# Last layer of a two-layer decoder: three stages one behind the other, or one block that takes them batch by batch

**Profile.** How to read it: one execution, slowest core, us unless ns; L and a number is a source line. 1 busy time by engine, 2 the same in 40 slices (tenths; PEclk the granted TensorE clock), 3 DMA queues, 4 the chain that set the end, 5 groups by cost and what they waited for, 6 DMA issues and landing times. The chain is left out here.

```text
span 927.5 us, 14693 instructions
## 1 busy us (share of the span) xinstructions
PE 702.8 (76%) x4937; PEld 418.3 (45%) x4979; DVE 722.2 (78%) x1562; ACT 463.1 (50%) x538; POOL 322.1 (35%) x224
## 2 busy tenths in 40 slices
PE   5999998656767766667666757999998977949653
PEld 4677766541333333233233335556564543626312
DVE  2878779858999999999999935668687839546397
ACT  5134141536888888788788851323231311123471
POOL 4002202302777877677767771000000011110002
PEclk9999898787788788887779767999999967979797
DMA  8100003002555565455555544300000000000001
GB/s 207 65 25 1 1 1 106 8 1 48 112 105 103 104 111 104 95 102 105 100 102 102 102 70 168 117 1 0 1 0 1 1 0 1 0 0 1 1 0 46
DMA packets 153560, 51.39 MB, mean 55 GB/s; under 512 B 137662, under 2 KB 152602, under 8 KB 153498
## 3 DMA queue, kind: packets, MB, share of 16 engines
q1 hardware_dynamic: 152954, 50.11, 25.4%
q10 hardware_dynamic: 544, 0.52, 0.2%
HBM read 16.01 MB, written 1.05 MB: 18 GB/s over the span
## 5 line engine op out<-in xcount | busy, mean ns | idle before, releaser
L1238 DVE TENSOR_SCALAR_CACHE_REDUCE att_sc<-att_pS 128x1024 f32<-128x1024 f32 x256 | 310.0, 1215 | 5.1 <-ACT att_pr L1295 4.6
L1295 ACT ACTIVATE att_pr<-att_sc,att_nb,sq_all 128x2048 uint8<-128x2048 f32 x128 | 268.0, 2094 | 52.7 <-DVE att_nb L1250 52.7
L1176 POOL CAST att_pt<-att_pk 128x2048 bf16<-128x2048 uint8 x128 | 242.1, 1893 | 116.3 <-DMA att_pk<-att_pr 113.4
L1198 PE MATMUL att_pS<-kT,qT 128*128 128x512 bf16 x470 | 182.8, 471 | 101.5 <-DVE att_sc L1238 91.3
L1198 PEld LDWEIGHTS att_pS<-kT,qT 128*128 (+1 forms) x512 | 30.8, 101 | 183.1 <-issue 124.4
L1209 PEld LDWEIGHTS att_pO<-V,att_pt 128*128 128x128 bf16 x2048 | 75.9, 101 | 53.9 <-issue 28.3
L1486 POOL TENSOR_SCALAR rstd<-mv 128x2 f32<-128x2 f32 (+1 forms) x22 | 5.5, 249 | 268.1 <-DVE mv L1478 268.1
L1209 PE MATMUL att_pO<-V,att_pt 128*128 128x16 bf16 x2048 | 73.6, 172 | 8.7 <-POOL att_pt L1176 8.7
L1717 ACT ACTIVATE moe_h<-moe_pU,bcol 128x512 f32<-128x512 f32 x32 | 22.0, 687 | 93.0 <-PE moe_pU L1637 93.0
L1637 PE MATMUL moe_pU<-moe_xT,wup 128*128 128x512 f32 x128 | 62.6, 615 | 0.0
L1660 PE MATMUL moe_pE<-wdn,moe_hh 128*128 128x256 f32 x192 | 46.4, 385 | 1.6 <-DVE moe_xt L1805 1.6
(11 more groups left out here) (288 smaller groups left out, 1211.9 us busy)
## 6 DMA issues: line engine op xcount, KB each, us to landing
wdn<-in_ctx SPq DMA_DIRECT2D x4, 512.0 KB, 4.2
att_pk<-att_pr SPq DMA_TRANSPOSE x128, 3.1
ffn_wf<-in_L_ffn_w_gating SPq DMA_DIRECT2D x2, 1024.0 KB, 6.1
mem<-in_ctx SPq DMA_DIRECT2D x4, 512.0 KB, 9.3
ffn_wf<-in_L_ffn_w_linear SPq DMA_DIRECT2D x1, 1024.0 KB, 9.6
out<-X SPq DMA_DIRECT2D x4, 256.0 KB, 2.1
X<-in_x SPq DMA_DIRECT2D x1, 768.0 KB, 10.2
wup<-in_L_ffn_Wup SPq DMA_DIRECT2D x2, 384.0 KB
```

The lines of the kernel that those rows point to most:

```text
L1176: nc.gpsimd.tensor_copy(pt[:, r, :].rearrange("p (j b q) -> p j b q", b=2, q=P), pk[:, r, :, :].bitcast(U8).rearrange("p j (q b) -> p j b ...
L1198: last = nc.tensor.matmul(pS[:, half, n * 512:(n + 1) * 512], qT[:, h, bass.ds((2 * i + c) * P, P)], kT[:, h // 2, k0:k0 + 512], start=Tru ...
L1238: nc.vector.tensor_scalar(sc[:, r, half * HK:(half + 1) * HK], pS[:, half, :], 1.0, None, ALU.mult, ALU.max, accum_out=mx[:, r, half:half ...
L1295: nc.scalar.activation(pr[:, r, :], sc[:, r, :], ACT.Exp, bias=nb[:, r:r + 1], scale=sq[:, bass.ds(gu, 1)], accum_out=den[:, c, h:h + 1]). ...
```

**Old kernel.**

| | before |
|---|---|
| device time, median of 3 runs | 932.59 us (929.59 to 932.95) |
| the profiled execution | 929.18 us, span 927.5 us |
| TensorE matmul busy | 702.8 us (76%) |
| VectorE (DVE) busy | 722.2 us (78%) |
| ScalarE (ACT) busy | 463.1 us (50%) |
| GpSimd (POOL) busy | 322.1 us (35%) |

**Task.**

```python
def _L1_attn_ref(x, time_mix_k, time_mix_r, Wk, Wr, Wv, time_decay, ln_gamma, ln_beta):
    xx = jnp.concatenate([x[:, 1:2, :], x[:, :-1, :]], axis=1) - x
    k = jnp.einsum('btc,hc->bth', x + xx * time_mix_k, Wk)       # HIDDEN = 352
    r = jnp.einsum('btc,hc->bth', x + xx * time_mix_r, Wr)
    w = jnp.exp(-jnp.exp(time_decay))
    def step(state, kr):
        k_t, r_t = kr
        state = state * w + jax.nn.relu(k_t)
        return (state, state * r_t)
...
    out = jnp.einsum('bth,ch->btc', out, Wv)
    # layer norm with ln_gamma and ln_beta
...
def _L1_xattn_ref(hidden_states, memory_tokens, memory_mask):
    scores = jnp.einsum('bsd,bmd->bsm', hidden_states, memory_tokens) * scale
    attn = jax.nn.softmax(jnp.where(memory_mask[:, None, :], scores, neg_inf), axis=-1)
    readout = jnp.einsum('bsm,bmd->bsd', attn, memory_tokens)
...
def _L1_ffn_ref(x, w_gating, w_linear):
    # _qdot: both factors rounded to e4m3, the product in bf16; HIDDEN = 1024
    activations = jax.nn.gelu(_qdot(x, w_gating[0])) * _qdot(x, w_gating[1])
    return _qdot(activations, w_linear)
...
    x = _layernorm(x + _L1_attn_ref(x, ...))
    x = _layernorm(x + _L1_xattn_ref(x, ctx_2048, mask_BxS2_bk0))
    x = _layernorm(x + _L1_ffn_ref(x, L1_ffn_w_gating, L1_ffn_w_linear))
```

**Change tried.** The calls of the three blocks give way to one block, `last_layer`. A slot holds batch s of the time mix, batch s - 1 of the memory read and batch s - 2 of the feed forward, so that four batches take six slots. In each slot every engine runs pieces of the three stages in a fixed order. Tiles are one batch wide: a projection has 256 columns where it had 512, the scan runs over the three thirds of one batch (768 columns) where it ran over one third of four (1024), and a feed-forward piece on ScalarE is 512 wide, two hidden pieces of one batch, where it was 1024. On VectorE the activation pieces stay 1024 wide. The eight PSUM banks are shared among the stages, and one bank, `pX`, takes all turns but those of the probabilities. The residual `xb` is made for each batch, and the memory is turned batch by batch where it was turned at the end of the time mix. Helpers that are left out hold the operations of before for one batch.

```diff
             with ExitStack() as experts:
                 sb, sem = places(nc, experts)
                 mixture(nc, d, g, moe, mix, mem, feed_forward_weights(d, g, sb, sem))
-            time_mix(nc, d, g, mix, mem)
-            memory_read(nc, d, g, mem)
-        feed_forward(nc, g, out)
+            last_layer(nc, d, g, mix, mem, out)
...
-def time_mix(nc, d, g, mix, mem):
...
-def memory_read(nc, d, g, tokens):
...
-def feed_forward(nc, g, out):
...
+def last_layer(nc, d, g, mix, tokens, out):
+    NH = len(HC)
+    MT = MEM // P
+    FC = FH // P
+    NP = 4
...
+        pX = pb("pX", [P, 512])
+        pK = pb("pK", [P, 3, 512])
+        pS = pb("pS", [P, 2, MEM])
+        pG = pb("pG", [P, 512])
+        pU = pb("pU", [P, 512])
+        pV, pO, pY = pK[:, 0, :], pS[:, 0, :], pG[:, :]
...
+        SLOTS = range(B + 2)
+        def stages(s):
+            return [b if 0 <= b < B else None for b in (s, s - 1, s - 2)]
...
+            for s in SLOTS:
+                t, m, f = stages(s)
+                if t is not None:
+                    residual(t)
+                    inner.rsqrt(pool, tiles(t))
+                if m is not None:
+                    after_read.rsqrt(pool, tiles(m))
+                if f is not None:
+                    after_ffn.rsqrt(pool, tiles(f))
+                if t is not None:
+                    after_mix.rsqrt(pool, tiles(t))
...
+            def turn(b, free, n, done):
+                pe.wait_ge(free, n)
+                for c in range(EC):
+                    for t in range(2):
+                        last = nc.tensor.transpose(pX[:, c * S + t * P:c * S + (t + 1) * P], X[:, 2 * b + t, c * P:(c + 1) * P], ident[:, :])
+                last.then_inc(done, 1)
...
+            def project(b):
+                pe.wait_ge(s_xm, 2 * b + 2)
+                if b:
+                    pe.wait_ge(s_vt, b)
+                    pe.wait_ge(s_so, 2 * b)
+                def product(m, hc, dst):
+                    n = HC[hc]
+                    for c in range(EC):
+                        last = nc.tensor.matmul(dst, wT[:, m, c, hc * P:hc * P + n], xm[:, m, c, :], start=(c == 0), stop=(c == EC - 1))
+                    return last
+                for hc in range(2):
+                    last = product(0, hc, pK[:, 0, hc * S:(hc + 1) * S])
+                last.then_inc(s_kp, 1)
+                product(0, 2, pK[0:HC[2], 1, 0:S])
+                product(1, 2, pK[0:HC[2], 1, S:2 * S]).then_inc(s_kp, 1)
+                for hc in range(2):
+                    last = product(1, hc, pK[:, 2, hc * S:(hc + 1) * S])
+                last.then_inc(s_rp, 1)
...
+            def scores(b):
+                pe.wait_ge(s_x2, b + 1)
+                pe.wait_ge(s_mT, EC * b + EC)
+                for t in range(2):
+                    if b:
+                        pe.wait_ge((s_y, s_pT)[t], 2 * b)
+                    for c in range(EC):
+                        last = nc.tensor.matmul(pS[:, t, :], xT2[:, c, t * P:(t + 1) * P], memT[:, c, b * MEM:(b + 1) * MEM],
+                                                start=(c == 0), stop=(c == EC - 1))
+                    last.then_inc(s_sc, 1)
...
+            def gate_up(b, j):
+                pe.wait_ge(s_x8, b + 1)
+                for m, pp, free, done in ((0, pG, s_gb, s_g), (1, pU, s_ub, s_u)):
+                    if m == 0 and j == 0:
+                        pe.wait_ge(s_yb, b)
+                    else:
+                        pe.wait_ge(free, NP * b + j)
+                    for q in range(2):
+                        hc = 2 * j + q
+                        for c in range(EC):
+                            last = nc.tensor.matmul(pp[:, q * S:(q + 1) * S], wb[:, 2 * m + c, hc * P:(hc + 1) * P], x8[:, c, :],
+                                                    start=(c == 0), stop=(c == EC - 1))
+                    last.then_inc(done, 1)
...
+            turn(0, s_xT, 0, s_xTp)
+            turn_memory(0, s_xT, 1)
+            for s in SLOTS:
+                t, m, f = stages(s)
+                if f is not None:
+                    pe.wait_ge(s_mx, f + 1)
+                    turn(f, *((s_xT, s + 1) if s < B else (s_mT, EC * B) if s == B else (s_x2, B)), s_x3p)
+                    gate_up(f, 0)
+                if m is not None:
+                    pe.wait_ge(s_tx, m + 1)
+                    turn(m, *((s_x8, f + 1) if f is not None else (s_xT, 2)), s_x2p)
+                    scores(m)
+                if f is not None:
+                    gate_up(f, 1)
+                if t is not None:
+                    project(t)
+                if m is not None:
+                    turn_probabilities(m, 0)
+                    turn_probabilities(m, 1)
+                if f is not None:
+                    gate_up(f, 2)
+                if m is not None:
+                    read(m)
+                if f is not None:
+                    gate_up(f, 3)
+                if t is not None:
+                    outputs(t)
+                    if t:
+                        turn_memory(t, s_x2, t)
+                    if t + 1 < B:
+                        turn(t + 1, s_mT, EC * t + EC, s_xTp)
+                if f is not None:
+                    linear(f)
...
+            def gate(b, j):
+                act.wait_ge(s_g, NP * b + j + 1)
+                nc.scalar.activation(gb[:, j % 2, :], pG[:, :], ACT.Copy).then_inc(s_gb, 1)
+            def gelu(b, j):
+                if b:
+                    act.wait_ge(s_ab, 2 * (b - 1) + j // 2 + 1)
+                act.wait_ge(s_u, NP * b + j + 1)
+                nc.scalar.activation(ub[:, j, :], pU[:, :], ACT.Copy).then_inc(s_ub, 1)
+                act.wait_ge(s_gb, NP * b + j + 1)
+                nc.scalar.activation(ge[:, j, :], gb[:, j % 2, :], ACT.Gelu_apprx_tanh).then_inc(s_ge, 1)
...
+            turned(0)
+            memory_turned(0)
+            for s in SLOTS:
+                t, m, f = stages(s)
+                if f is not None:
+                    rounded(f)
+                    gate(f, 0)
+                if m is not None:
+                    turned_again(m)
+                if f is not None:
+                    gelu(f, 0)
+                    gate(f, 1)
+                    gelu(f, 1)
+                if t is not None:
+                    relu(t)
+                if m is not None:
+                    exps(m, 0)
+                    exps(m, 1)
+                    probabilities_turned(m, 0)
+                    probabilities_turned(m, 1)
+                if f is not None:
+                    gate(f, 2)
+                    gelu(f, 2)
+                    gate(f, 3)
+                    gelu(f, 3)
+                if t is not None:
+                    if t:
+                        memory_turned(t)
+                    if t + 1 < B:
+                        turned(t + 1)
+                if f is not None:
+                    taken(f)
...
+            def scan(b):
+                dve.wait_ge(s_kk, 2 * b + 2)
+                if b:
+                    dve.wait_ge(s_vp, b)
+                flat = lambda v: v.rearrange("p h n -> p (h n)")
+                chain(nc.vector.tensor_tensor_scan(flat(st), flat(A), flat(kk), 0.0, ALU.mult, ALU.add))
+            def times_r(b):
+                n = HC[2]
+                nc.vector.tensor_tensor(out=st[0:n, 2, :], in0=pK[0:n, 1, S:2 * S], in1=st[0:n, 2, :], op=ALU.mult).then_inc(s_so, 1)
...
+            def activations(b, q):
+                dve.wait_ge(s_ge, NP * b + 2 * q + 2)
+                dve.wait_ge(s_ub, NP * b + 2 * q + 2)
+                both = lambda v: v[:, 2 * q:2 * q + 2, :].rearrange("p j n -> p (j n)")
+                nc.vector.tensor_tensor(out=ab[:, :], in0=both(ge), in1=both(ub), op=ALU.mult).then_inc(s_ab, 1)
+                dve.wait_ge(s_ab, 2 * b + q + 1)
...
+            for s in SLOTS:
+                t, m, f = stages(s)
+                if t is not None:
+                    mixed(t)
+                if s == 0:
+                    constants()
+                    masks()
+                if m is not None:
+                    soften(m, 0)
+                    soften(m, 1)
+                if f is not None:
+                    activations(f, 0)
+                if t is not None:
+                    scan(t)
+                    times_r(t)
+                if f is not None:
+                    activations(f, 1)
+                if t is not None:
+                    inner_stats(t)
+                if m is not None:
+                    read_added(m)
+                if f is not None:
+                    ffn_added(f)
+                if t is not None:
+                    mix_added(t)
+                if m is not None:
+                    read_normed(m)
+                if f is not None:
+                    ffn_normed(f)
+                if t is not None:
+                    mix_normed(t)
```

(196 more changed lines are left out.)

386 lines of the change are left out of this document (50 added, 336 removed).

**Predicted.** A chain of handoffs across in-order engines, 36 us per full slot against VectorE's 27.9, was taken as the bound. Slots summed to 175 us against 165.5, about 9 longer: 941 us, 8 times in 10 between 920 and 957.

**Effect.** The edit cost 2.4% of the run time.

The changed kernel takes 954.75 us (median of 4 runs, 951.54 to 958.54) against 932.42 us for the kernel before (4 runs, 929.59 to 932.95). The ratio is 1.0239, with a 95% interval of 1.0219 to 1.0259: slower by 22.3 us.

The account below looks back on a forecast made before the run.

Parts of the forecast that it names:

- the pipeline's ends eat what its middle wins: Last layer in six slots: gains of the full slots lost in the outer ones, about 9 us longer than before.
- the 22 and 24 us: First slot (time mix alone) and last slot (feed forward alone) of the last layer, forecast at 22 and 24 us.
- a full slot takes 36 us or more and not VectorE's 28: Slots with all three stages: the chain across engines takes 36 us, well over VectorE's 27.9 us of work.
- The chain that was added up: Full slot, from one normalised time mix to the next: serial steps across the engines, 36 us together.
- the second activation set: Full slot's chain: two operations of 1.2 us and three cheaper ones, 4.1 us.
- Six passes of 0.6 and a load of 1.3: Full slot's chain: third and fourth gate, up and gelu on ScalarE with one table load, put down as 6.5 us.
- Turn and copy: First step of the full slot's chain, after a normalised time mix, 1.5 us.
- gate and projection: Full slot's chain, the step after the scores, 6.5 us.
- scores of 512 columns, 8 records at 0.45, 3.6: Full slot's chain, score matmuls on TensorE: eight records at 0.45 us each, 3.6 us.
- the sum of 175: Six slots of the last layer, 22 + 27 + 37 + 36 + 29 + 24 = 175 us, against 165.5 before.
- the table loads: Exp between the gelus adds some six ScalarE function table loads, 8 us, partly on the full slot's chain.
- The way to the other side: Handoffs overlap better, full slots near VectorE's 28 us, layer 148, kernel 915 us; chance of over 0.5% faster 0.28.

**Why the prediction was right in direction and short in size.**

The change was forecast to make the kernel slower, by about 9 us at 941; it became slower by 22.3 us at 954.75, inside the range of 920 to 957 but more than double the size forecast.

**Main cause of the outcome.** The new block puts the handoffs of three stages in series. Within a slot every engine runs its pieces in a fixed order, each batch has one buffer, and the turn that opens the slot after a full one waits for the memory read's normed tiles, which VectorE writes only after the additions of all three stages. VectorE's work in the last layer stayed at 110 us while its idle time grew from 54 to 77. Reordering the same pieces on all engines, and nothing else, brought the kernel from 954.75 to 935.71 us, 19 of the 22.3 us. Half of that order, on TensorE and ScalarE or on VectorE, brought 2.8 us (not clear of noise) and none. Part of the 19 us came through TensorE's clock, which fell in the waits that the order had made: with these waits filled by matmuls of no use, and the order left alone, the kernel was 8.3 us faster. The Trainium skill has the rule in "PSUM — Partial Sum Buffer" (Engine vs sequencer instructions): the queues of ScalarE, VectorE and GpSimd are strictly first in, first out, and matmuls start in program order. The traces agree: in the fourth slot the time mix's output product had its input at 874.9 us and began at 879.2, behind the memory read in TensorE's program, and VectorE's addition for the memory read, whose product ended at 878.5, stood behind the wait for the gelu until 880.6 and the activations after it.

**Half right: the pipeline's ends eat what its middle wins.** The first and last slots hold one stage each and took 23.9 and 25.5 us (22 and 24 forecast). With the three stages taken one after another in the same batch-wide pieces the kernel took 987.0 us: the cut alone costs 54 us over before, since the stages of before already overlapped inside themselves, tile against tile, and the interleaving earns 32 back. The prediction did not name the first; it lay in the 22 and 24 us that it gave to one stage alone, where a quarter of that stage had taken 15 before. Measured, the two full slots hold half of the layer's work and took 76.0 us, 6 less than half of the 164.2 of before; the other four took 111.2, 29 more. The ends do eat more than the middle wins: the first, fifth and last slots took 9 to 10 us each over what their share of the stages took before, the second hardly more. With the reordered slots the first, second and last cost the same within 1 us, the fifth fell by 8, and the kernel is 2.9 us over before.

**Right: a full slot takes 36 us or more and not VectorE's 28.** Measured: 36.4 and 39.6. The chain that was added up, through scores, projection, probabilities, the last gelus and the second activation set, is the chain of the trace, and in the third slot it took 36.3 us from one normalised time mix to the next (820.5 to 856.8) where 36 were forecast. Term by term there is luck in it. Six passes of 0.6 and a load of 1.3 make 4.9 and not the 6.5 that was put down for them; the trace has 6.5 there, but of other pieces, with the memory read's product (3.5 us), which the forecast left out, in place of the third gelu's passes and its load. Turn and copy took 3.0 for 1.5, since the turn stood behind another one and a gate and an up product, and gate and projection 4.4 for 6.5.

**Wrong: the size, by the rate given to TensorE.** The step that failed was the term "scores of 512 columns, 8 records at 0.45, 3.6". That rate was read in the middle of a busy stretch of the time mix. The four batches' scores took 5.2, 3.7, 6.0 and 6.7 us, at a granted clock of 0.71, 0.99, 0.62 and 0.55, and the linear products behind VectorE's last waits 3.5 to 3.6 us where they take 1.9 at full clock. The scores alone are 7 us over the rate. By slots the sum of 175 fell 12 us short of the measured 187.2, 3.6 of them in the fourth slot (39.6 for 36) and 5.9 in the fifth (34.9 for 29). In the fifth the scores took 3.1 us more than forecast, the linear product 1.7 more than at full clock, and the way from the first turn to the scores 5.2 where it took 3.6 at full clock: together about 6 us (an estimate from these rows). With matmuls of no use in the waits the fourth slot's scores took 3.7 us and the slot 35.9, the forecast of it, and the kernel 946.5 us, so the clock costs 8 us at least. It is a follower, not a rival: the clock fell because the order left TensorE idle for 5.9 to 7.5 us ahead of those scores, and with the other order three of the four scores ran at 3.7 us without any filling.

**Nearly right: the table loads.** Some six more were forecast, 8 us of ScalarE, partly on the chain. Six more there were, of 1.28 us; leaving the gelu out, and all of them with it, gave 2.7 us, not clear of noise. The loads on the chain were the three ahead of the exps and not, as forecast, one among the gelus. The Trainium skill's "ScalarE: Activation LUTs" (What ACT_TABLE_LOAD costs) gives 1283 ns for the load and a drain of 1380 ns beside it. The load agrees; the second part does not show: the gelu begins 0.02 us after the load, and the load 0.02 us after the copy before it (837.07, 837.09 to 838.37, 838.39).

**The way to the other side.** It was that handoffs overlap better, full slots take 28 to 29 us and the layer 148. A better order was there, and its full slots took 31.7 and 31.2 us. Still the layer took 167.3 us and not 148, because the outer slots stayed at 24 to 27 us each. That order reached 935.7 us, just above the kernel before (ratio 1.0038). Whether any order of these pieces beats the three stages was not tried.

**What to carry to other kernels.**

Before stages are interleaved, ask how much they overlap inside themselves: here cutting them into single-buffered batches cost 54 us, more than the 32 (in the better order 51) that interleaving earned. In a software pipeline on in-order engines, write down one slot's program for every engine together and follow the piece that opens the next slot; whatever stands ahead of it on any engine is in series with it, and here moving it on some of the engines only moved the wait. Price matmuls by a row that has the same wait in front of it, not by a row of a busy stretch: eight records took 3.6 us in one and 5.2 after a wait in the same trace. And price them as a range: at the head of a slot they took anything from 3.7 to 6.7 us. "Perfetto Trace Analysis" of the Trainium skill (Optimization Strategy) says that interleaving regimes with different busy engines may improve performance; here VectorE and TensorE were both busy for two thirds of the layer before, and the first order tried made it 2.4% slower.

**What the runs showed of the hardware that was not expected.**

Filling a wait does not always save the clock. With TensorE filled until 2.5 us before the fourth slot's turn the scores took 3.71 us, but in the second slot, with a gap of 2.4 us, still 5.36, and in the fifth, with 3.0 us, still 6.00. Nor does a long wait always slow the scores. With VectorE's part of the new order alone, waits of 7.2 and 7.3 us stood before the third and fourth slots and the scores still took 3.70 and 3.71; the turn and the first gate product right behind those waits took 1.12 and 1.04 us where they take 0.66 and 0.60 at full clock. With the part of TensorE and ScalarE alone, two waits of 5.85 us were followed by scores of 3.70 and 6.08. What tells these apart was not tried.

GpSimd's addition for the residual slows VectorE beside it. Both began within 0.1 us of each other at the end of the first slot of the changed kernel:

```profile
789.53 1.26 POOL L1974 TENSOR_TENSOR last_xb<-X,rows 128x512 f32<-128x512 f32 x1
789.60 1.67 DVE L1498 TENSOR_SCALAR X<-last_y,mv,rstd 128x256 f32<-128x256 f32 x2 [1.15 <-POOL rstd L1487]
```

Two normalisations of 0.41 us each took 1.67 us together, and one of them 1.35. The same stands at the end of the second and third slots (1.68 and 1.56 us), about 2.7 us more in all than at the undisturbed 0.73 of the fourth. Only at the end of the first slot is that on the path, where the turn at 791.33 waits for these tiles; in the full slots it comes after other work of TensorE (turns at 821.73 and 858.06, tiles ready at 820.47 and 856.79). "SBUF — State Buffer" of the Trainium skill (Who interferes with whom) describes a port pair that the two engines share and lock by the instruction; the trace agrees in that VectorE's operation ends only after GpSimd's has (790.79). No run moved the addition away, so its price for the kernel is not shown.
